# Flamingo block on one core: order of VectorE's first steps, zero products on TensorE, and pad rows from two queues

**Profile.** One profiled execution on the slowest core, in us unless ns is written; L12 is line 12 of the kernel. 1 busy time (PEld: TensorE's weight loads), 2 busy tenths in 40 slices (PEclk: granted clock), 3 DMA queues, 4 the chain that ended last, 5 costly groups with the idle time before them and its releaser, 6 DMA issues.

```text
span 2057.2 us, 57101 instructions
## 1 busy us (share of the span) xinstructions
PE 1943.0 (94%) x19223; PEld 1472.1 (72%) x19223; DVE 1406.2 (68%) x4535; ACT 1035.6 (50%) x2759; POOL 835.2 (41%) x989
## 2 busy tenths in 40 slices
PE   3999999999999999849999999999999999999998
PEld 1455555555555555427789989998998998899897
DVE  6688888888888888547975555555555555555554
ACT  1677777777777777613333333333333333333332
POOL 4567777777777777430023211112211121212122
PEclk8899999999999999859999999999999999999999
DMA  3556666656656665432226444352251252252251
GB/s 111 154 185 189 195 188 192 190 190 190 190 190 190 190 190 185 165 105 77 76 67 198 100 131 117 99 152 37 35 157 28 40 155 35 35 155 32 37 156 26
DMA packets 218339, 264.15 MB, mean 128 GB/s; under 512 B 58930, under 2 KB 198964, under 8 KB 218164
## 3 DMA queue, kind: packets, MB, share of 16 engines
q1 hardware_dynamic: 192580, 227.07, 34.2%
q0 software_dynamic: 25584, 34.75, 9.5%
HBM read 334.46 MB, written 100.31 MB: 211 GB/s over the span
## 4 chain that ended last, share of the span: by engine, by line
PE 81%; DVE 5%; issue 5%; ACT 5%; DMA 1%; SPq 1%; POOL 1%; ACTq 0%; DVEq 0%; POOLq 0%
PE pair L919 40%; PE o_ps L919 17%; PE ctx_ps L919 9%; PE misc L919 7%; PE self_ps L919 3%; PE misc L932 3%; ACT p L835 1%; DVE negall L1265 1%; PE ctx_ps L982 1%; DVE xr L1349 1%; ACT p L840 1%; ACT oT L825 1%; PE pair L947 1%; DVE gall L1317 1%; ACT xT L825 1%
## 5 line engine op out<-in xcount | busy, mean ns | idle before, releaser
L919 PE MATMUL pair<-eTh,wb 128*128 128x256 f16 (+1 forms) x4800 | 661.5, 262 | 1.5 <-DVE eTl L1503 1.5
L906 ACT ACTIVATE sg<-pair 128x256 f32<-128x256 f32 x540 | 206.9, 383 | 675.7 <-PE pair L919 675.7
L1592 DVE TENSOR_TENSOR h<-sg,pair 128x256 f32<-128x256 f32 x540 | 227.2, 421 | 429.8 <-ACT sg L906 428.6
L805 POOL DMA_INDIRECT out<-held,toki x122 | 190.3, 1560 | 755.5 <-DVE held L1514 638.4
L919 PEld LDWEIGHTS pair<-eTh,wb 128*128 128x128 f16 x4800 | 442.8, 99 | 45.7 <-DVE eTl L1503 1.9
L1265 DVE TENSOR_REDUCE negall<-pair 128x2 f32<-128x666 f32 x512 | 425.5, 833 | 69.3 <-PE pair L919 60.6
L919 PE MATMUL pair<-eTl,wb 128*128 128x256 f16 (+1 forms) x2400 | 433.6, 262 | 0.0
L835 ACT ACTIVATE p<-self_ps 128x512 f32<-128x512 f32 x512 | 305.1, 596 | 214.0 <-PE self_ps L919 205.8
L919 PE MATMUL pair<-kst,qst 48*128 48x333 f16 x1024 | 235.4, 312 | 6.2 <-DMA kst<-k_turn 4.6
L919 PEld LDWEIGHTS pair<-eTl,wb 128*128 128x128 f16 x2400 | 225.1, 98 | 22.2
L1508 DVE TENSOR_TENSOR hl<-h,hh 128x256 f16<-128x256 f32 x540 | 225.2, 417 | 0.0
(11 more groups left out here) (269 smaller groups left out, 2962.8 us busy)
## 6 DMA issues: line engine op xcount, KB each, us to landing
wb<-wsplit SPq DMA_DIRECT2D x76, 3072.0 KB, 12.9
wsplit<-wout SPq DMA_DIRECT2D x32, 768.0 KB, 3.3
kst<-k_turn SPq DMA_DIRECT2D x128, 126.0 KB, 2.5
xe<-slots SPq DMA_DIRECT2D x60, 260.0 KB, 2.9
qst<-q_turn SPq DMA_DIRECT2D x128, 96.0 KB, 2.2
k_turn<-ks SPq DMA_DIRECT2D x32, 336.0 KB, 2.9
xb<-x SPq DMA_DIRECT2D x32, 256.0 KB
q_turn<-qs SPq DMA_DIRECT2D x32, 256.0 KB, 2.1
```

Of the source, the lines that this page charges most:

```text
L805: pool.indirect_dma_start(out=out[:], out_offset=bass.IndirectOffsetOnAxis(ap=toki[:, t.k, s:s + 1], axis=0), in_=held[:, t.k, s], in_offs ...
L906: act.activation(sg[:, c % 2], bank[c % 4 // 2][:, c % 2, 0:TS], ACT.Silu, scale=1.0 / WS).then_inc(silu_done, 1)
L919: return pe.matmul(out_, l, r, start=start, stop=stop, **kw)
L1592: dve.tensor_tensor(h32[:, c % 2], sg[:, c % 2], bank[c % 4 // 2][:, c % 2, TS:2 * TS], ALU.mult).then_inc(mult_done, 1)
```

**Starting point.**

| | before |
|---|---|
| time, median of 3 runs | 2063.0 us (2060.28 to 2063.53) |
| the profiled execution's own time | 2059.11 us |
| its span | 2057.2 us |
| TensorE matmul (PE) busy | 1943.0 us, 94% of the span |
| VectorE (DVE) busy | 1406.2 us, 68% |
| ScalarE (ACT) busy | 1035.6 us, 50% |
| GpSimd (POOL) busy | 835.2 us, 41% |

**Task.**

```python
x = x + tanh(g_xattn) * attention(layernorm(x), ctx)   # 16 heads of 16; keys: 77 context rows and 256 own rows
x = x + tanh(g_ffn) * experts(layernorm(x))

def experts(x):                                        # 8192 tokens, 8 experts, inner width 1024
    probs = softmax(x @ router_gate)
    topw, topi = top_k(probs, 2); topw = topw / (topw.sum(-1) + 1e-9)
    gates = zeros((T, E)).at[arange(T)[:, None], topi].set(topw)
    top_g, tok_idx = top_k(gates.T, cap)               # each expert takes its best 2560 tokens
    xe = x[tok_idx]
    h = silu(xe @ gate_w) * (xe @ up_w)
    return scatter_add(tok_idx, (h @ down_w) * top_g)
```

**Modification.** On VectorE, the two large fills (`kst` and `va`) move from the program's start to behind the split of the query and key weights; that split waits for the load of `wraw` alone, which has a semaphore of its own now, and moves from slot 8 to slot 14 of round -3; the other constants move from slot 0 to slot 14 of round -2. TensorE waits for the split weights at the first query step instead of at its start. TensorE gets products of a 128x128 by a 128x256 tile of float16 zeros, whose results nobody reads: 40 at its start, 100 behind the turned gates, and in named slots of the first and the last rounds the counts of `KEEP_BUSY_AT`, written to the score bank that is free then. The eight stores of pad rows, all on the SP queue before, are issued by SP (even experts) and ScalarE (odd experts).

```diff
@@ -58,2 +58,6 @@
 
+KEEP_BUSY = (40, 100)
+KEEP_BUSY_AT = {(-2, 2): 24, (-2, 14): 20, (-1, 2): 20, (B, 9): 20, (B, 15): 28, (B + 1, 2): 4, (B + 1, 13): 24}
+KEEP_BUSY_AT |= {(B - 1, h): 4 for h in range(4, 16)} | {(B, h): 4 for h in range(6)}
+
 
@@ -227,2 +231,3 @@
         ident = sb("ident", [128, 128])
+        idle = sb("idle", [128, 256], F16)
         tri = sb("tri", [128, 128], F16)
@@ -379,2 +384,4 @@
         s_made = sem("const_made")
+        s_wqkv = sem("w_qkv_loaded")
+        s_idle = sem("idle_operand_made")
         s_pmade = sem("pool_const_made")
@@ -488,2 +495,10 @@
 
+        def store_pads(eng, kind, experts):
+
+            eng.wait_ge(s_padi, 1)
+            for e in experts:
+                r0 = nc.values_load(padi[0:1, e:e + 1], engines=(kind,), min_val=0, max_val=E * REGION - TS,
+                                    skip_runtime_bounds_check_because="no expert has more than T slots")
+                eng.dma_start(slots[bass.ds(r0, TS)].rearrange("(s p) c -> p s c", p=128), padrow[:]).then_inc(s_pads, 16)
+
         block = ctx_stack.enter_context(nc.Block())
@@ -571,3 +586,3 @@
             load_x(at(0))
-            sp.dma_start(wraw[:], wqkvT.rearrange("(k p) n -> p k n", p=128)).then_inc(s_const, 16)
+            sp.dma_start(wraw[:], wqkvT.rearrange("(k p) n -> p k n", p=128)).then_inc(s_wqkv, 16)
             for a in range(4):
@@ -630,7 +645,3 @@
 
-            sp.wait_ge(s_padi, 1)
-            for e in range(E):
-                r0 = nc.values_load(padi[0:1, e:e + 1], engines=(mybir.EngineType.SP,), min_val=0, max_val=E * REGION - TS,
-                                    skip_runtime_bounds_check_because="no expert has more than T slots")
-                sp.dma_start(slots[bass.ds(r0, TS)].rearrange("(s p) c -> p s c", p=128), padrow[:]).then_inc(s_pads, 16)
+            store_pads(sp, mybir.EngineType.SP, range(0, E, 2))
             sp.wait_ge(s_tabs, 1)
@@ -818,3 +829,3 @@
         def _(act):
-            act.wait_ge(s_const, 224)
+            act.wait_ge(s_const, 208)
             act.activation(tgx[:], tgx[:], ACT.Tanh).then_inc(s_tanh, 1)
@@ -885,2 +896,3 @@
             batches(act, body)
+            store_pads(act, mybir.EngineType.Activation, range(1, E, 2))
 
@@ -1030,2 +1042,4 @@
                     if name == "q" and halves[0] == 0:
+                        if isinstance(b.n, int) and b.n == 0:
+                            pe.wait_ge(s_made, 1)
                         pe.wait_ge(x_split, b.n + 1)
@@ -1062,4 +1076,16 @@
 
+            def keep_busy(products, to):
+
+                for _ in range(products):
+                    mm(to, idle[:, 0:128], idle[:], True, True)
+
+            def fill(n, h):
+
+                u = 0 if n < 0 else B * H + sum(1 for x in lone_slots(S_LAG, RIDERS) if x < (n, h))
+                wait(pe, maxed, u - 1)
+                keep_busy(KEEP_BUSY_AT[n, h], bank[u % 2][:, 0, 0:256])
+
+            pe.wait_ge(s_idle, 1)
+            keep_busy(KEEP_BUSY[0], self_ps[:, 0:256])
             pe.wait_ge(s_pmade, 2)
-            pe.wait_ge(s_made, 1)
 
@@ -1067,2 +1093,4 @@
                 for h in range(H):
+                    if isinstance(b.n, int) and (b.n, h) in KEEP_BUSY_AT:
+                        fill(b.n, h)
                     turn_maxima(b, h)
@@ -1091,2 +1119,3 @@
             last.then_inc(s_gt, 1)
+            keep_busy(KEEP_BUSY[1], self_ps[:, 0:256])
 
@@ -1180,4 +1209,3 @@
 
-            dve.memset(kst[:], MSCALE).then_inc(s_cleared, 1)
-            dve.memset(va[:], 1.0).then_inc(s_cleared, 1)
+            dve.memset(idle[:], 0.0).then_inc(s_idle, 1)
 
@@ -1192,3 +1220,3 @@
             def first_constants():
-                dve.wait_ge(s_const, 224)
+                dve.wait_ge(s_wqkv, 16)
                 link(dve.tensor_scalar(wraw[:, :, 0:256], wraw[:, :, 0:256], D ** -0.5, None, ALU.mult))
@@ -1197,4 +1225,7 @@
                 dve.sem_inc(s_made, 1)
+                dve.memset(kst[:], MSCALE).then_inc(s_cleared, 1)
+                dve.memset(va[:], 1.0).then_inc(s_cleared, 1)
 
             def other_constants():
+                dve.wait_ge(s_const, 208)
                 halves(wv, wraw[:, :, 512:768])
@@ -1369,5 +1400,5 @@
                 for h in range(H):
-                    if isinstance(b.n, int) and (b.n, h) == (-3, 8):
+                    if isinstance(b.n, int) and (b.n, h) == (-3, 14):
                         first_constants()
-                    if isinstance(b.n, int) and (b.n, h) == (-2, 0):
+                    if isinstance(b.n, int) and (b.n, h) == (-2, 14):
                         other_constants()
```

**Effect.** About level: a run takes 0.47% less time than it did.

| | before | after |
|---|---|---|
| time, median of 7 runs each | 2061.31 us (2060.28 to 2064.15) | 2051.89 us (2049.81 to 2057.57) |
| ratio | | 0.9953, 95% interval 0.9942 to 0.9965 |
| profiled execution's own time, span | 2059.11 us, 2057.2 us | 2057.57 us, 2055.8 us |
| PE matmul busy | 1943.0 us | 1977.3 us |

The kernel is faster by 9.4 us, half of the 18 forecast, inside the range of 2030 to 2057 us. The execution that was profiled after is the slowest of its seven, 5.7 us over their median. So gains are read at landmarks, place by place, and not from its end. The landmark used most is the residual sum of a batch, the step of VectorE that adds the attention's output to `x`.

What follows compares the result with a forecast made beforehand. At the attention stage's two ends no engine is full: PE, at its lower clock, waits for chains through other engines, so savings there should reach the kernel's end. 4 + 4 + 6 + 3 + 1 = 18, so 2045 us, range 2030 to 2057.

Steps and rivals of the forecast that it cites:

- The start: First key split some 8 us earlier; the other constants then delay the first row maxima, giving about half back: 4 us gained.
- The clock at the start: Around 40 us, at 0.50 granted, score and query products take twice as long; a warm clock saves perhaps 4 of 25 us.
- The last rounds: End of attention: if zeros lift the clock, the 30 us to the last projection lose about 8, less about 2: 6.
- Between the stages: First 24 expert products take 5.14 us where 12 take 1.33 later; with the products around them, about 3 us gained.
- The pads: Pad stores before the experts: two queues through 4 us sooner, but the tables end near 920 us too: 1 us counts.
- The slower case: Last round: clock stays at half, 72 zero products lengthen the chain 16 us against 8 gained elsewhere: 2071 us; slower 0.07.

**Why the prediction had the direction right and the size twice too large.**

The main cause is two parts of the change that add up. The zero products in the last rounds of the attention stage (148) and between the stages, behind the turned gates (100), raise the granted clock there, from 0.62 and 0.50 to 0.90 and 0.89 in 860 to 895 and 895 to 925 us. Taking these 248 out of the change leaves 0.9981 of the time before in place of 0.9953, so they are worth some 5.8 us (0.0028 of 2061 us). VectorE's new order is the rest: the change without any zeros is at 0.9983, 3.5 us of 2060. Together 9.3 us, where 9.4 were measured. The split is less sure than the sum: on one chip, the change with all pad stores on one queue took 2048.77 us, and VectorE's new order alone, also with one queue and without any zeros, 2052.53 us, so that all zeros together are worth only 3.8 us there.

- The start, forecast 4 us from the order of VectorE's steps: right. The first key split moved from 28.49 to 21.93 us, 6.6 us where 8 were forecast; the other constants then stood in front of the first row maxima, which moved by 3.7 us. In the six profiles with the new order, the residual sum of batch 0 (the step that adds its attention output to `x`) came 2.64 to 4.85 us earlier.
- The clock at the start, forecast 4 us: this step failed, it gained nothing that the runs show. The words were "a warm clock can save perhaps 4 us of 25". The zeros did raise the clock, but where PE then had to wait, and it fell again before the busy stretch. In the changed kernel it was up from 29.1 to 36.0 us, and four query products at 30.20 us took 0.61 us; with the 104 zero products of the start taken out of the change they took 1.03 us. But PE, its zeros done, stood idle for 2.8 of the 4.1 us from 31.8 to 35.9 us, first while VectorE made the other constants and then behind row maxima; the first row maxima came at 33.43 us with these zeros and at 33.42 us without. A low stretch of 23.9 us follows: from 40 to 60 us, 0.50 was granted with them and without them, with PE 9.75 and 9.76 us busy of the first ten. In three kernels with the new order and the zeros at the start, batch 0's residual sum was 2.75, 4.85 and 4.65 us early, in three without these zeros 2.64, 3.85 and 4.36. Whether closing the gap of PE would keep the clock up wasn't tried.
- The last rounds, forecast 6 us: mechanism right, size too large by half. From batch 28's to batch 31's residual sum the changed kernel took 3.8 us less than before; over four profiles with the zeros of the last rounds and four without, the means differ by 4.0 us. The step from batch 30 to 31 took 17.30 us in all four with them, at full clock, and 20.50 to 21.81 us in three of the four without. In the fourth the clock was up from 875 to 885 us without them, and it took 16.17 us: the zeros work through the clock, and against this one trace they cost about a microsecond themselves. Part of the whole stretch is no matter of these zeros: a save of row maxima, issued 3.3 us after the load of the first expert's 3 MB of weights, takes 10.6 us before and 11.2 us after, and PE waits 4.5 and 5.0 us for it. Less this wait, the stretch took 71.8 to 73.2 us in the four profiles with these zeros and 74.4 to 78.7 us in the four without.
- Between the stages, forecast 3 us for the clock: right in the changed kernel, but not each time. Its first 24 expert products took 2.8 us where they took 5.1 us before, and from the first load of expert rows to the second tile 2.9 us were gained. In the change with one store queue 2.8 us were gained. But with the same 248 zeros in VectorE's old order, and in the change without the zeros of the start, the first 24 products took 4.5 and 5.3 us, and only 1.1 and 0.5 us were gained: there the clock fell again as they began or just before. Over four profiles with the 248 zeros and four without, the means differ by 1.5 us.
- The pads, forecast 1 us for the second queue: this step failed as well. From the counts of rows per expert to the issue of the first load of expert rows, four kernels with one queue took 12.09 to 12.24 us, and four with two queues 12.10, 12.13, 12.33 and, in the changed kernel itself, 13.78 us. A store took 4.9 to 5.5 us to land from two queues and 3.2 to 3.6 us from one. The issue time was saved and paid again on the DMA engines, whose share is 0.83 and 249 GB/s in 910 to 920 us. The Trainium skill says this under "DMA: Bandwidth & Descriptors", section "Issuing engines are not separate DMA queues": DMAs started from several engines run on the same 16 DMA engines, and starting them from more than one saves only the time to start them. The traces agree, with no gain in the load of rows.
- The slower case, 72 zero products lengthening a chain at half clock to 2071 us, did not come: from 870 to 900 us the granted clock was 1.00.

Put together, with the means over the profiles: of the 18 us forecast, 4 were for a clock at the start that saved nothing, 2 too much for the last rounds, 1.5 too much between the stages and 1 for the pads. That leaves 9.5. That it meets the measured 9.4 so closely is in part luck, since single profiles of kernels with the same code in the last rounds differ there by up to 6 us.

Two things stay open. VectorE's new order alone, with one queue and no zeros, measured 0.9957 in 4 runs (6.9 us by the medians), against 0.9983 in 12 runs with two queues (4.4 us). The intervals just touch, and the traces show no cost of the second queue between these two (12.09 and 12.10 us from the counts to the load of rows); in them the difference lies in the last rounds, 77.76 against 83.45 us with the same code there. Of these 5.7 us, 4.6 are the wait for the row maxima, 0.2 against 4.8 us. Whether that holds for the runs without a profile isn't shown. And the change without the zeros at the start had the lowest time, 2047.79 us, but its trace gains that in the last rounds too, so that the zeros at the start cost something isn't shown.

**What to carry to other kernels.**

Zero products on TensorE paid here where its clock was low and its work was on the chain to the end. At the start, where the clock rose while TensorE waited for VectorE and fell again before its busy stretch, they added instructions and no gain that the runs show. Before splitting DMA issues over two queues, see whether the load that follows waits for issue or for the DMA engines: time to landing that grows as issue shrinks, as from 3.2 to 5.5 us here, is the sign of the second. After a reordering, follow its gain from landmark to landmark, since a step that moves out of one wait can become the next one.

**What the runs showed of the hardware that was not expected.**

The granted clock stays low in busy stretches too: from 36.0 to 59.8 us of the changed kernel it was 0.50 throughout, with PE 9.75 us busy of the ten from 40 to 50 us and 9.09 of the next ten. The Trainium skill, "TensorE: Matmul & The Clock Gate", Part 1, holds that the throttled state is the default and that activity releases it. The last rounds agree (0.55 to 0.70 in 860 to 895 us without zeros there, 0.90 to 0.95 with them); the stretch at the start does not, and no run explains why.

Where the low stretches fall differs between executions of like code: the first low stretch of the last rounds began at 844.9 us in the changed kernel, and at 825.6 us in the change without the zeros at the start, ahead of the save of the row maxima, which was issued at 831.5 us. PE worked at half clock there and didn't wait for the save at all, where it waited 5.0 us in the changed kernel. The stretch from batch 28 to batch 31 took 78.25 us in the one and 72.14 in the other: a low clock cost less where it fell beside a wait.
